# A second expert stage whose weighted output rows are added in DRAM into two sums, and a stage that joins them

**Profile.** One profiled execution on the slowest core, in us unless ns is written; L12 is line 12 of the kernel. 1 busy time (PEld: TensorE's weight loads), 2 busy tenths in 40 slices (PEclk: granted clock), 3 DMA queues, 4 the chain that ended last, 5 costly groups with the idle time before them and its releaser, 6 DMA issues. The chain is left out here.

```text
span 934.5 us, 13899 instructions
## 1 busy us (share of the span) xinstructions
PE 783.0 (84%) x3856; PEld 502.5 (54%) x3857; DVE 535.0 (57%) x1198; ACT 319.5 (34%) x632; POOL 301.7 (32%) x306
## 2 busy tenths in 40 slices
PE   7797756999999997887899997456999999999910
PEld 5575543666666665445456554254566666666610
DVE  3536861222222221587788885794766777766628
ACT  2124331222222222112567674253322222222217
POOL 0156301111111111036433331002566666666420
PEclk9798877999999999899899998777999999999965
DMA  8620166000000000202700000771222222222239
GB/s 259 256 105 1 58 213 186 23 22 22 22 22 22 22 22 18 90 1 91 270 1 0 0 0 1 233 307 34 74 84 90 84 85 89 84 90 86 66 132 351
DMA packets 46077, 84.53 MB, mean 90 GB/s; under 512 B 5664, under 2 KB 31136, under 8 KB 45792
## 3 DMA queue, kind: packets, MB, share of 16 engines
q1 hardware_dynamic: 36544, 58.21, 17.7%
q0 software_dynamic: 9504, 25.96, 9.0%
HBM read 64.89 MB, written 19.27 MB: 90 GB/s over the span
## 5 line engine op out<-in xcount | busy, mean ns | idle before, releaser
L1855 PE MATMUL psum<-weights,stage 128*128 x320 | 146.6, 601 | 2.0 <-ACT stage L1908 1.7
L1048 POOL DMA_INDIRECT stage<-xn,source x99 | 97.9, 988 | 137.9 <-issue 56.3
L1120 PE MATMUL psum<-weights,stage 128*128 x304 | 139.1, 601 | 0.6 <-ACT stage L1183 0.6
L1219 DVE TENSOR_TENSOR rows<-psum,rows 128x512 f32<-128x512 f32 x38 | 26.3, 692 | 171.4 <-ACT rows L1174 171.4
L1054 POOL DMA_INDIRECT y<-bias,dest x80 | 79.7, 997 | 64.7 <-DVE bias L1821 52.6
L1800 DVE TENSOR_TENSOR stage<-psum,rows 128x512 f32<-128x512 f32 x80 | 51.5, 686 | 75.2 <-PE psum L1855 75.2
L1855 PEld LDWEIGHTS psum<-weights,stage 128*128 128x128 f32 x320 | 58.6, 193 | 61.7 <-issue 61.7
L1120 PEld LDWEIGHTS psum<-weights,stage 128*128 128x128 f32 x304 | 55.8, 193 | 57.4 <-issue 57.4
L1876 PE MATMUL psum<-weights,proj 128*128 x320 | 75.9, 380 | 2.1 <-ACT proj L1916 2.1
L1054 POOL DMA_INDIRECT y<-stage,dest x19 | 18.8, 991 | 173.9 <-ACT stage L1188 173.9
L1139 PE MATMUL psum<-weights,rows 128*128 x304 | 72.1, 380 | 1.5 <-ACT rows L1178 1.5
(11 more groups left out here) (225 smaller groups left out, 1375.6 us busy)
## 6 DMA issues: line engine op xcount, KB each, us to landing
weights<-in_L_ffn_gate_up_proj SPq DMA_DIRECT2D x16, 512.0 KB, 10.0
rows<-y SPq DMA_DIRECT2D x12, 512.0 KB, 8.7
weights<-in_L_ffn_Wg SPq DMA_DIRECT2D x4, 1024.0 KB, 11.1
weights<-in_L_ffn_Wu SPq DMA_DIRECT2D x4, 1024.0 KB, 13.1
xn<-stage SPq DMA_DIRECT2D x8, 512.0 KB, 3.2
weights<-in_L_ffn_Wd SPq DMA_DIRECT2D x4, 1024.0 KB, 9.7
weights<-in_L_ffn_down_proj SPq DMA_DIRECT2D x16, 256.0 KB, 5.5
rows<-_L_ffn_gate_up_proj_bias SPq DMA_DIRECT2D x1, 4096.0 KB, 15.9
```

Source lines behind the costliest of these rows:

```text
L1048: pool.indirect_dma_start(rows_in[:, i], None, a[f"xn{n}"], bass.IndirectOffsetOnAxis(ap=m.source[:, b:b + 1], axis=0)).then_inc(rows_in_s ...
L1120: mm = pe.matmul(ps[:, :], xt[:, c], rhs, start=(c == 0), stop=(c == DC - 1))
L1219: steps.did(dve.tensor_tensor(prod[:, u], g_ps[u][:, :], sig[:, u], ALU.mult))
L1855: mm = pe.matmul(gu[u][:, w], xt[:, u, w, c], rhs, start=(c == 0), stop=(c == DC - 1))
```

**Timings so far.**

- time, median of 3 runs: 935.82 us (934.37 to 941.65)
- profiled execution: its time, its span: 936.3 us, 934.5 us
- TensorE (PE) busy over the span: 783.0 us (84%)
- TensorE busy in the expert stage, 700 to 740 us and 820 to 860 us: 40.00 of 40.00 us, both times
- the other engines there, 820 to 860 us: VectorE (DVE) 29.36, ScalarE (ACT) 11.75, GpSimd (POOL) 25.84 us
- last phase, 905 to 934 us: VectorE 22.79, ScalarE 20.51 us; DMA engines busy 0.94, 361 GB/s
- of it, 915 to 925 us: DMA engines busy 1.03, 414 and 409 GB/s; VectorE and ScalarE busy throughout
- granted TensorE clock in the expert stage from 660 us: 1.00

**Reference program.**

```python
x = x + _L1_ffn_ref(_layernorm(x, axis=-1), ...)

def _L1_ffn_ref(hidden_states, router_weight, router_bias, gate_up_proj, gate_up_proj_bias, down_proj, down_proj_bias):
    ...
    logits = x @ router_weight.T + router_bias
    top_val, top_idx = jax.lax.top_k(logits, TOP_K)          # TOP_K = 4 of E = 16
    top_val = jax.nn.softmax(top_val, axis=-1)
    router_scores = jnp.zeros_like(logits).at[jnp.arange(T)[:, None], top_idx].set(top_val)
    gate_up = jnp.einsum('th,ehd->etd', x, gate_up_proj) + gate_up_proj_bias[:, None, :]
    gate = gate_up[..., ::2]
    up = gate_up[..., 1::2]
    gate = jnp.minimum(gate, LIMIT)
    up = jnp.clip(up, -LIMIT, LIMIT)
    glu = gate * jax.nn.sigmoid(gate * ALPHA)
    out = jnp.einsum('etd,edh->eth', (up + 1.0) * glu, down_proj) + down_proj_bias[:, None, :]
    out = out * router_scores.T[:, :, None]
    out = out.sum(axis=0)
```

**Change tried.** The routing phase writes the 16 weights of each token, zero for experts that it did not take, behind its normalized row in `xn1`, whose rows become 272 elements wide; a gather brings row and weights together. ScalarE copies each block's weight column out of the gathered tile, and when VectorE has added the down bias ScalarE multiplies the output rows by the weights. The scatter is now an indirect DMA with an addition in DRAM: even blocks into `out`, odd blocks into `sum1`, at the token's own row. `x` is stored to `out` ahead of it (in the phase of the logits), and `sum1` is set to zero in the first expert stage. GpSimd waits, before each scatter, until the scatter before it into the same sum has landed. The buffer of a gather comes free when ScalarE has taken the weights, not when TensorE has turned the rows. The last phase reads both sums in eight parts each (4.2 MB), adds them on VectorE and writes the result (2.1 MB).

```diff
@@ -707,7 +707,8 @@
     down = m.stage[:, 5120:5376].rearrange("p (i n) -> p i n", i=2)
-    xn_rows = a[f"xn{n}"].rearrange("(t p) d -> p t d", p=P)
+    xn_rows = a[f"xn{n}"][:, 0:D].rearrange("(t p) d -> p t d", p=P)
+    x_stored = sem(f"x_stored{n}")
@@ -807,10 +808,14 @@
         def _(sp):
+            if n == 1:
+                sp.dma_start(a["out"][0:TOKENS].rearrange("(t p) d -> p t d", p=P), m.x[:]).then_inc(x_stored, 16)
             for q in range(NCH):
...
             sp.wait_ge(stored, 16 * NCH)
+            if n == 1:
+                sp.wait_ge(x_stored, 16)
@@ -843,9 +848,10 @@
     top, top_at = m.top, m.top_at
+    owner = take(NB * E).rearrange("p (b e) -> p b e", b=NB)
     top_atf = take(8 * T).rearrange("p (t k) -> p t k", t=T)
-    wide = E if K == 1 else K
-    ex = take(wide * T).rearrange("p (t k) -> p t k", t=T)
+    ex = take(E * T).rearrange("p (t e) -> p t e", t=T)
+    scores_ready, scores_stored = m.sem(f"scores_ready{n}"), m.sem(f"scores_stored{n}")
     exs = take(T)
@@ -858,7 +864,6 @@
     blk, row = take(K * T), take(K * T)
-    owner = take(NB * E).rearrange("p (b e) -> p b e", b=NB)
     ownf, ownc, digits = take(NB), take(NB), take(NB // 2 + 2)
@@ -872,8 +877,8 @@
             did, wait = steps.did, steps.wait
-            best = top[:, :, 0:1].to_broadcast([P, T, wide])
-            dve.tensor_tensor(ex, m.logits[:, :, 0:E] if K == 1 else top[:, :, 0:K], best, ALU.subtract).then_inc(shifted, 1)
+            best = top[:, :, 0:1].to_broadcast([P, T, E])
+            dve.tensor_tensor(ex, m.logits[:, :, 0:E], best, ALU.subtract).then_inc(shifted, 1)
             did(dve.tensor_copy(top_atf, top_at))
@@ -890,6 +895,10 @@
             dve.wait_ge(exped, 1)
+            if K > 1:
+                dve.wait_ge(hot_ready, 1)
+                did(dve.tensor_tensor(ex, ex, hots.rearrange("p e t -> p t e"), ALU.mult))
+                wait()
             did(dve.tensor_reduce(exs, ex, X_AXIS, ALU.add))
@@ -897,8 +906,7 @@
                 wait()
-                did(dve.tensor_tensor(m.pick_w[:, 0:K].rearrange("p k t -> p t k"), ex,
-                                      exs.unsqueeze(2).to_broadcast([P, T, K]), ALU.mult))
+                dve.tensor_tensor(ex, ex, exs.unsqueeze(2).to_broadcast([P, T, E]), ALU.mult).then_inc(scores_ready, 1)
@@ -978,7 +986,7 @@
             did(dve.tensor_tensor(m.dest[:, 0:NB], gap, tb, ALU.add))
-            did(dve.tensor_single_scalar(m.source[:, 0:NB], srci, K.bit_length() - 1, ALU.arith_shift_right))
+            did(dve.tensor_copy(m.source[:, 0:NB], srci))
@@ -1006,10 +1014,13 @@
+                sp.wait_ge(scores_ready, 1)
+                sp.dma_start(a["xn1"][:, D:D + E].rearrange("(t p) e -> p t e", p=P), ex).then_inc(scores_stored, 16)
                 sp.dma_start(m.rows[:, 0:E1 * 2 * F1],
...
                              a["L1_ffn_down_proj_bias"].rearrange("e f -> (e f)").partition_broadcast(P)).then_inc(m.w1_in, 16)
+                sp.wait_ge(scores_stored, 16)
@@ -1037,7 +1048,7 @@
-def gather_and_scatter(m, pool, a, n, rows_in, rows_in_sem, rows_taken, out, out_ready, stored, nb, bufs, lag):
+def gather_and_scatter(m, pool, a, n, rows_in, rows_in_sem, rows_taken, out, out_ready, stored, nb, bufs, lag, targets, add=False):
@@ -1051,8 +1062,15 @@
             pool.wait_ge(out_ready[i], d // bufs + 1)
-            pool.indirect_dma_start(a[f"y{n}"], bass.IndirectOffsetOnAxis(ap=m.dest[:, d:d + 1], axis=0),
-                                    out[:, i], None).then_inc(stored[i], 16)
+            at = bass.IndirectOffsetOnAxis(ap=m.dest[:, d:d + 1], axis=0)
+            if add:
+                chains = len(targets)
+                if d >= chains:
+                    pool.wait_ge(stored[(d - chains) % bufs], 16 * ((d - chains) // bufs + 1))
+                ins = pool.indirect_dma_start(targets[d % chains], at, out[:, i], None, compute_op=ALU.add)
+            else:
+                ins = pool.indirect_dma_start(targets[0], at, out[:, i], None)
+            ins.then_inc(stored[i], 16)
     for i in range(bufs):
@@ -1070,6 +1088,8 @@
     y_ready = sem("e0_y_ready")
+    zeroed, sum_zeroed = sem("zeroed"), sem("sum_zeroed")
+    zero = m.rows[:, 4096:4096 + D]
     m.ctx_again = m.stage[:, 1024:5120].rearrange("p (t n) -> p t n", t=T)
@@ -1089,7 +1109,8 @@
         def _(pool):
-            gather_and_scatter(m, pool, a, 0, xg, rows_in, [turned], yo, [y_ready], stored, NB, BUFS, 2)
+            pool.memset(zero, 0.0).then_inc(zeroed, 1)
+            gather_and_scatter(m, pool, a, 0, xg, rows_in, [turned], yo, [y_ready], stored, NB, BUFS, 2, [a["y0"]])
@@ -1100,6 +1121,9 @@
             sp.dma_start(m.ctx_again, a["ctx_2048"].rearrange("(t p) d -> p t d", p=P)).then_inc(m.c_w_in, 16)
+            sp.wait_ge(zeroed, 1)
+            sp.dma_start(a["sum1"].rearrange("(t p) d -> p t d", p=P), zero.unsqueeze(1).to_broadcast([P, T + 1, D])).then_inc(sum_zeroed, 16)
+            sp.wait_ge(sum_zeroed, 16)
@@ -1221,62 +1245,6 @@
-def last_combine_phase(m, a):
@@ -1758,6 +1726,8 @@
     taken = [sem(f"e1_taken{i}") for i in range(BUFS)]
+    weight_taken = [sem(f"e1_weight_taken{i}") for i in range(BUFS)]
+    out_biased = [sem(f"e1_out_biased{i}") for i in range(BUFS)]
     out_ready = [sem(f"e1_out{i}") for i in range(BUFS)]
@@ -1767,10 +1737,12 @@
     s = m.stage
-    xg = s[:, 0:1024].rearrange("p (i n) -> p i n", i=BUFS)
-    gu_sb = s[:, 1024:3072].rearrange("p (u w n) -> p u w n", u=2, w=2)
-    sig = s[:, 3072:4096].rearrange("p (u w n) -> p u w n", u=2, w=2)
-    xt = s[:, 4096:5120].rearrange("p (u w c n) -> p u w c n", u=2, w=2, c=DC)
+    gu_sb = s[:, 0:2048].rearrange("p (u w n) -> p u w n", u=2, w=2)
+    sig = s[:, 2048:3072].rearrange("p (u w n) -> p u w n", u=2, w=2)
+    xt = s[:, 3072:4096].rearrange("p (u w c n) -> p u w c n", u=2, w=2, c=DC)
+    xg = s[:, 4096:4096 + BUFS * ROW1].rearrange("p (i n) -> p i n", i=BUFS)
+    WEIGHTS = 4
+    row_w = s[:, 5312:5312 + 4 * WEIGHTS]
     ht = m.proj[:, 0:1024].rearrange("p (u w c n) -> p u w c n", u=2, w=2, c=DC)
@@ -1789,7 +1761,7 @@
         def _(pool):
-            gather_and_scatter(m, pool, a, 1, xg, rows_in, taken, yo, out_ready, stored, NB, BUFS, 10)
+            gather_and_scatter(m, pool, a, 1, xg, rows_in, weight_taken, yo, out_ready, stored, NB, BUFS, 10, [a["out"], a["sum1"]], add=True)
@@ -1819,7 +1791,7 @@
                     dve.tensor_tensor(yo[:, i], y_ps[u][:, w * D:(w + 1) * D], db[:, bass.ds(e[w] * D, D)],
-                                      ALU.add).then_inc(out_ready[i], 1)
+                                      ALU.add).then_inc(out_biased[i], 1)
@@ -1868,7 +1840,7 @@
                 if not isinstance(j, int) or j >= 1:
-                    pe.wait_ge(out_ready[2 * u + 1], j)
+                    pe.wait_ge(out_biased[2 * u + 1], j)
                 for w, e in enumerate(experts):
@@ -1903,43 +1875,91 @@
         def _(act):
-            def keep_rows(p, u):
-                act.wait_ge(taken[2 * u + 1], p // 2 + 1 if isinstance(p, int) else p)
+            def keep_rows(j, u):
+                act.wait_ge(taken[2 * u + 1], j + 1)
                 act.copy(xt[:, u], x_turn[:, :].rearrange("p (w c n) -> p w c n", w=2, c=DC)).then_inc(xt_ready, 1)
-            def sigmoid(p, u):
-                act.wait_ge(gate_ready, p + 1)
+            def take_weights(j, u):
+                for w, e in enumerate(experts(act, j * 2 + u)[0]):
+                    i = 2 * u + w
+                    act.copy(col(row_w, (j % 4) * WEIGHTS + i), col(xg[:, i], e + D)).then_inc(weight_taken[i], 1)
+
+            def weigh_out(j, u):
+                for i in (2 * u, 2 * u + 1):
+                    act.wait_ge(out_biased[i], j + 1)
+                    act.wait_ge(weight_taken[i], j + 1)
+                    act.activation(yo[:, i], yo[:, i], ACT.Copy, scale=col(row_w, (j % 4) * WEIGHTS + i)).then_inc(out_ready[i], 1)
+
+            def sigmoid(j, u):
+                act.wait_ge(gate_ready, j * 2 + u + 1)
                 act.activation(sig[:, u], gu_sb[:, u, :, 0:F1], ACT.Sigmoid, scale=ALPHA).then_inc(sig_ready, 1)
-            def keep_hidden(p, u):
-                act.wait_ge(h_turned, p + 1)
+            def keep_hidden(j, u):
+                act.wait_ge(h_turned, j * 2 + u + 1)
                 act.copy(ht[:, u], h_turn[:, :].rearrange("p (w c n) -> p w c n", w=2, c=DC)).then_inc(ht_ready, 1)
...
             def step(j, u, last=False):
-                p = j * 2 + u
-                keep_hidden(p - 2, u)
+                keep_hidden(j - 1, u)
                 if not last:
-                    act.wait_ge(taken[2 * (1 - u) + 1], j + u + 1)
-                    act.copy(xt[:, 1 - u], x_turn[:, :].rearrange("p (w c n) -> p w c n", w=2, c=DC)).then_inc(xt_ready, 1)
-                sigmoid(p, u)
+                    keep_rows(j + u, 1 - u)
+                if not isinstance(j, int) or j + u >= 2:
+                    weigh_out(j - 2 + u, 1 - u)
+                if not last:
```

(67 more changed lines are left out.)

**After the run.** Slower: a run takes 3.0% more time than it did.

The kernel became slower: 967.0 us (median of 4 runs, 961.41 to 970.76) against 937.88 us (median of 4), a ratio of 1.0305 with a 95% interval of 1.0231 to 1.0379. The forecast was 933.5 us, in a range of 925 to 952. The profiled execution took 961.41 us, the fastest of the four, and its span is 959.6 us against 934.5, so the traces have 25.1 of the 29 us between them.

A forecast was written before the change was run, and what follows sets the result against it. TensorE was taken to bound the expert stage. The span of 934.5 us, plus 7.5 for the stage's end, minus 10.2 for the last phase, plus 1 for stores, gave 932.8; in time about 933.5 us, range 925 to 952.

The forecast's parts named there:

- the middle of the stage would stay TensorE's: Expert stage: with one scatter per chain and pair, the wait fits into TensorE's 5.95 us, so TensorE still sets the pace.
- GpSimd's 5.2 us of issues for a pair: Expert stage: two gathers and two scatters, each 0.99 us and 0.30 us of gap, take GpSimd 5.2 us in all.
- The landing: Expert stage: an adding scatter lands about 4 us after issue (3 to 5), a plain one 2.4; up to 5.6 fits.
- an issue of over 1.4 us: Expert stage, way to slower: issue costing GpSimd over 1.4 us lets chains or GpSimd set the pace; slower had chance 0.23.
- The spare time of GpSimd: Expert stage: GpSimd has 0.8 us to spare in a pair of blocks of about 5.95 us.
- ScalarE's 11.75 of 40 us as room: Expert stage: ScalarE, busy 11.75 of 40 us, has room for weighing and copies.
- The end of the stage: After ScalarE's last copy: six scatters in two chains land at 906.4 instead of 898.9, costing 7.5 us.
- The last phase: From its first DMA to the end: 6.3 MB instead of 10.5 MB, 20.4 us instead of 30.6, saving 10.2 us.
- The other stores: Store of x, the scores and the zeroing, outside the last phase: mostly hidden, given 1 us.

**Why the prediction was wrong.**

**The main cause.** The expert stage left TensorE's pace for GpSimd's. A scatter that adds in DRAM takes GpSimd 1.59 us to issue, a plain one 0.99 us. GpSimd issues two gathers and two scatters for each pair of blocks, each with a gap of 0.30 us. With the longer issue that is 1.59 + 1.15 + 1.59 + 0.99 + 4 x 0.30 = 6.5 us, and with nothing to wait for the issues stretch to 6.7 us, where TensorE needs 6.04. The stretch from the first gather to the last down matmul grew from 253.7 to 283.3 us, more than the whole loss of 25.1 us between the two profiled spans. In the old kernel the adding scatter alone, with nothing else of the change, lengthened it by 19.5 us, and GpSimd stood still only for its own gaps between issues; with plain scatters in the changed kernel 18.4 of the 29.6 us came back.

**The step that failed** is that the middle of the stage would stay TensorE's. It rested on GpSimd's 5.2 us of issues for a pair, which took an adding scatter's issue to be as long as a plain one's, 0.99 us, and on the thought that the price of the addition lies in its landing. The issue measured 1.59 us. The landing was foreseen well: about 4 us was assumed, 3.8 measured, and by the prediction's own sum up to 5.6 us would have fitted. It was the wrong quantity. With four sums in place of two, so that a scatter waits for the fourth before it and not the second, the stretch was 284.5 us, no shorter. The prediction did name an issue of over 1.4 us as one way to a slower kernel, without a row for it, and weighed all ways to slower with 0.23. The spare time of GpSimd, 0.8 us in a pair, was 0.4 us for each scatter, less than the 0.60 us that came on top. (The pair was read as 5.95 us; 5.93 and 6.15 us alternate before the change, 6.04 in the mean, so it was 0.9 us, which changes nothing.) A margin this thin on the engine whose instruction changes its kind deserved more weight.

**A second cause was not foreseen at all**: a loop through three engines. GpSimd's program fixes the order gather, scatter, gather, scatter. In the changed kernel ScalarE weighs a finished block only after it has copied the turned rows of the next pair, and these wait for a gather. So gather, turn, copy, weighing, scatter and next gather follow each other: 3.04 us from the gather's issue to the turn of its rows, 0.47 to the copy, 0.49 to the weighing, 0.78 to the scatter, 1.91 to the next gather, 6.7 us in all. With plain scatters that loop is still longer than TensorE's 6.04 us (6.4 us in the mean from one scatter into `out` to the next), and the stretch was 264.9 us. Under adding scatters the loop is just as long as GpSimd's own issues, 6.7 us, so in the middle of the stage it costs nothing more. With ScalarE weighing first the stretch fell from 283.3 to 276.1 us, while the pairs in its middle stayed at 6.7. About 3 of these 7 us came from the first seven pairs, which TensorE then did at its own 6.04 us until GpSimd had fallen behind, and about 4 from pairs after 820 us whose gathers land late. With plain scatters and ScalarE weighing first, both at once, the stretch was 253.5 us. So the addition is worth 18 to 23 us and the order 7 to 11; they overlap. The prediction read ScalarE's 11.75 of 40 us as room and didn't ask behind what the new instruction would stand.

**The end of the stage** was sized about right: 7.5 us were forecast between the last matmul and the last landing, 8.5 measured. The reason given, ScalarE's last three pairs and two more rounds of each chain, is what the trace shows: the last scatters into one sum are 4.5 us apart. But the waits for the scatter before are the smaller part of it. With four sums the last scatters needed no such wait and still came 3.7 us for two, which is two issues of 1.55 us and two gaps, and the end became only 1.7 us shorter. The greater part is that the last six scatters start only when ScalarE weighs, 1.6 us before the last matmul ends, and take 1.85 us each, gap included, 11 us in all.

**The last phase** gained a little more than was forecast: from its first DMA to the end it took 19.5 us against a forecast of 20.4 and 30.6 before, and 1.7 us more came from a shorter way between the last landing and that first DMA. From the last landing to the end it gained 12.9 us.

**The other stores** (of `x`, the weights and the zeros) were given 1 us. The first gather came at 640.41 us, 640.54 before, so they cost nothing in the two profiled executions compared. In three kernels with the same stores, which differ from the changed one only in the expert stage, it came at 642.67 to 643.43 us, so 1 us was rather too little.

**What would have been without the loss in the stage** is shown by plain scatters with ScalarE weighing first: 932.86 us, a ratio of 0.9984 (0.996 to 1.0007). From the last landing to the end it took 24.5 us, 11.1 less than before the change. Of these, 3.8 go to the longer end of the stage (8.45 us from the last matmul to the last landing, 4.65 before) and 2.9 to the later first gather (643.43 us against 640.54), which leaves 4.6 us between the profiled spans, 929.9 and 934.5 us, and 2 us between the medians. So moving the sum of the experts into DRAM had little to win here even if the addition had been free.

The Trainium skill, DMA: Bandwidth & Descriptors, section SWDGE vs HWDGE vs iDMA, says that accumulation during a DMA can be issued from GpSimd only; by that the longer issue could not be moved to another engine. No run here tried one.

Three things stay open. The last seven gathers of the stage landed only 3.7 to 4.1 us after their issue in the changed kernel, where 3.0 us was the median in the middle of the stage, and the pairs took 7.5 to 7.8 us there. The change did not make them late: the same gathers took 3.6 to 3.9 us in the kernel before, where TensorE did not wait for them. The loop passes such a delay on, but why these gathers are late no run shows. Why the issues on GpSimd that stand beside adding scatters are longer, no run shows either. And 29 us lie between the medians where the traces have 25.1. The profiled execution was the fastest of the four, so where the others lost the rest is not shown.

**What to carry to other kernels.**

When a change gives a DMA another kind, price its issue on the engine that issues it, not only its landing, and compare with that engine's spare time in one turn of the loop, gaps included; an engine shown as 65% busy may have little room, since GpSimd's issues and gaps were 5.2 of 6.0 us here. When an engine gets a new instruction that another engine's in-order program waits for, write down what stands ahead of it and follow the chain once round: a loop that is longer than the turn of the slowest engine sets the pace though no engine in it is full (with plain scatters in the changed kernel TensorE was busy 39.03, GpSimd 27.02 and ScalarE 18.22 of 40 us). And before the work is moved from a last phase into a stage, count what its end will take, as each wait there is on the path.

**What the runs showed of the hardware.**

- An indirect scatter of 128 rows of 1 KB with addition in DRAM: 1.59 us to issue and 3.8 us to landing, a plain one 0.99 and 2.4. It also moves in more packets. GpSimd's queue has 9,504 packets for 99 gathers and 99 plain scatters, 48 each in the mean; with 80 of the scatters adding it has 17,184, so one that adds has 48 + 7,680 / 80 = 144. Its packets also take the DMA engines' time: they are busy 0.50 of the stage, against 0.28 before. The queue's line with adding scatters in the old kernel:
```profile
q0 software_dynamic: 17184, 25.96, 15.6%
```
- The Trainium skill, DMA: Bandwidth & Descriptors, section Anatomy of one DMA — SWDGE (gpsimd) path, puts descriptor generation down as small and variable, with many descriptors before its cost shows. This case differs: the issue grew by 0.60 us where the packets became three times as many. That the packets are the reason for it was not tried.
- Beside adding scatters other issues on GpSimd were longer too: gathers of unchanged width took 1.03 us in the mean of all 99 in the old kernel with adding scatters, 0.99 with plain ones. There adding scatters took 1.68 us in the mean, since every second one took about 1.73. But a plain issue is not always 0.99 us either. With plain scatters and ScalarE weighing first, every second scatter into `out` took 1.46 us, though GpSimd had idle time; why is not shown:
```profile
747.26 1.46 POOL L1070 DMA_INDIRECT out<-bias,dest  x1 [1.09 <-ACT bias L1891]
...
753.33 0.99 POOL L1070 DMA_INDIRECT out<-bias,dest  x1 [0.65 <-ACT bias L1891]
```
